# A decoder layer on one core: all query tiles of the cross-attention shifted by VectorE, both batches in one instruction

### What does this kernel compute?

```python
x = _layernorm(x + attn(x))                       # 32 batches, 64 rows, 512 columns, causal, 32 heads
x = _layernorm(x + _L0_xattn_ref(x, ctx, ctx, Wq, Wk, Wv, Wo, bo, g))
x = _layernorm(x + ffn(x))                        # 512 -> 1792 -> 512, silu gate

def _L0_xattn_ref(q, k, v, Wq, Wk, Wv, Wo, bo, g):    # 8 heads of 64
    qh = einsum('bcn,oc->bon', q, Wq).reshape(b, 8, 64, -1)
    kh = einsum('bcn,oc->bon', k, Wk).reshape(b, 8, 64, -1)
    vh = einsum('bcn,oc->bon', v, Wv).reshape(b, 8, 64, -1)
    qh = softmax(qh, axis=-2) * SCALE              # over the 64 of a head
    kh = softmax(kh, axis=-1)                      # over the 512 positions
    context = einsum('bhdn,bhen->bhde', kh, vh)
    out = einsum('bhde,bhdn->bhen', context, qh)
    ...                                            # Wo, bias, norm over channels, g
```

### What was edited?

VectorE shifts all four query tiles. The maximum, the shift, the exponential, and the sum with its reciprocal each handle both batches of a pair (128x1024) in one instruction. The identity matmuls and the bf16 identity are gone. The projection into a bank that held a query tile waits for the shift, no longer for the exponential. ScalarE copies key tile 0, in front of the exponential of query tile 0. The exponential of query tile 3 moves from the head of the next iteration to a place in front of the copy of query tile 0.

```diff
@@ GpSimd
                 def divide(i, n, b):
-                    pool.wait_ge(inv_done, 8 * i + 2 * n + b + 1)
+                    pool.wait_ge(inv_done, 4 * i + n + 1)
@@ ScalarE
                 def exp_q(i, n):
-                    for b in range(2):
-                        if n in vector_shifts:
-                            k = vector_shifts.index(n)
-                            act.wait_ge(vshift_done, 2 * len(vector_shifts) * i + 2 * k + b + 1)
-                            act.activation(e[:, n, b, :], e[:, n, b, :], ACT.Exp).then_inc(exp_done, 1)
-                        else:
-                            k = tensor_shifts.index(n)
-                            act.wait_ge(shift_done, 2 * len(tensor_shifts) * i + 2 * k + b + 1)
-                            act.activation(e[:, n, b, :], proj_bank(n, b), ACT.Exp).then_inc(exp_done, 1)
+                    act.wait_ge(shift_done, 4 * i + n + 5)
+                    act.activation(e[:, n, :, :], e[:, n, :, :], ACT.Exp).then_inc(exp_done, 2)
@@ ScalarE, iteration
                     if not first:
-                        exp_q(i - 1, 3)
                         copy_q(i - 1, 1, (1,))
...
                         split_ctx(i + 1)
+                    copy_k(i, 0)
                     exp_q(i, 0)
                     copy_k(i, 1)
...
                         split_x(i + 1)
+                    exp_q(i, 3)
                     copy_q(i, 0)
@@ VectorE
-                def max_q(i, n):
-                    for b in range(2):
-                        dve.wait_ge(p_done, 16 * i + 8 + 2 * n + b + 1)
-                        top = q_maxv[:, b, :] if n in vector_shifts else q_max[:, b, :]
-                        rows = proj_bank(n, b).rearrange("p (h d) -> p h d", d=HW)
-                        dve.tensor_reduce(top, rows, AX.X, ALU.max, negate=True).then_inc(qmax_done, 1)
-                        if n in vector_shifts:
-                            dve.wait_ge(qmax_done, 8 * i + 2 * n + b + 1)
-                            dve.tensor_tensor(e[:, n, b, :].rearrange("p (h d) -> p h d", d=HW), rows,
-                                              top.unsqueeze(2).broadcast_to([P, XH, HW]), ALU.add)\
-                               .then_inc(vshift_done, 1)
+                def shift_q(i, n):
+
+                    dve.wait_ge(p_done, 16 * i + 8 + 2 * n + 2)
+                    dve.tensor_reduce(q_max[:, n % 2, :, :], proj_heads(n), AX.X, ALU.max, negate=True).then_inc(qmax_done, 1)
+                    dve.wait_ge(qmax_done, 4 * i + n + 1)
+                    dve.tensor_tensor(e_heads(n), proj_heads(n),
+                                      q_max[:, n % 2, :, :].unsqueeze(3).broadcast_to([P, 2, XH, HW]),
+                                      ALU.add).then_inc(shift_done, 1)
 
                 def sum_q(i, n):
-                    for b in range(2):
-                        dve.wait_ge(exp_done, 16 * i + 8 + 2 * n + b + 5)
...
+                    dve.wait_ge(exp_done, 16 * i + 8 + 2 * n + 6)
+                    dve.tensor_reduce(q_sum[:, n, :, :], e_heads(n), AX.X, ALU.add).then_inc(sum_done, 1)
+                    dve.wait_ge(sum_done, 4 * i + n + 1)
+                    dve.reciprocal(q_inv[:, n, :, :], q_sum[:, n, :, :]).then_inc(inv_done, 1)
@@ VectorE, iteration
                     max_k(i, 3)
-                    copy_k(i, 0)
-                    max_q(i, 0)
+                    shift_q(i, 0)
                     invert_k_sums(i)
...
-                    max_q(i, 1)
+                    shift_q(i, 1)
                     sum_q(i, 0)
-                    max_q(i, 2)
+                    shift_q(i, 2)
                     sum_q(i, 1)
-                    max_q(i, 3)
+                    shift_q(i, 3)
                     sum_q(i, 2)
@@ TensorE
                 def project_k(i, j):
...
+                    if j < 2:
+                        pe.wait_ge(shift_done, 4 * i + j + 3)
                     for b in range(2):
-                        pe.wait_ge(exp_done, 16 * i + 2 * j + b + 1)
+                        if j >= 2:
+                            pe.wait_ge(exp_done, 16 * i + 2 * j + b + 1)
@@
                 def project_q(i, n):
...
+                    if n >= 2:
+                        pe.wait_ge(shift_done, 4 * i + n + 3)
                     for b in range(2):
-                        pe.wait_ge(exp_done, 16 * i + 8 + 2 * n + b + 1)
+                        if n < 2:
+                            pe.wait_ge(exp_done, 16 * i + 8 + 2 * n + b + 1)
@@
-                def shift_q(i, n):
-                    for b in (range(2) if n in tensor_shifts else ()):
-                        pe.wait_ge(qmax_done, 8 * i + 2 * n + b + 1)
-                        pe.matmul(proj_bank(n, b).rearrange("p (h d) -> p h d", d=HW), identb[:, :],
-                                  q_max[:, b, :].unsqueeze(2).broadcast_to([P, XH, HW]), start=False, stop=True,
-                                  skip_group_check=True).then_inc(shift_done, 1)
@@ TensorE, iteration
                         project_k(i, 0)
-                        shift_q(i - 1, 3)
                         transpose_q(i - 1, 1)
...
                     project_q(i, 1)
-                    shift_q(i, 0)
                     transpose_k(i, 2)
                     project_q(i, 2)
-                    shift_q(i, 1)
                     transpose_k(i, 3)
                     project_q(i, 3)
-                    shift_q(i, 2)
```

More of the change, by code:

```diff
@@ L32, in __init__ @@
         self.k_max, self.k_sum, self.k_inv = sb("k_max", [P, 4, 2, 1]), sb("k_sum", [P, 2, DC]), sb("k_inv", [P, 2, DC])
-        self.q_max, self.q_maxv = sb("q_max", [P, 2, XH], BF16), sb("q_maxv", [P, 2, XH])
+        self.q_max = sb("q_max", [P, 2, 2, XH])
         self.q_sum, self.q_inv = sb("q_sum", [P, 4, 2, XH]), sb("q_inv", [P, 4, 2, XH])
@@ L94, in low_part, with attention_phase @@
     return pool.tensor_tensor(split[rows], raw[rows], split[rows].bitcast(F32), ALU.subtract)
-def attention_phase(nc, semaphores, ps, ident, identb, zeroed, x_d, xT_d, wT_d, b_d, bo_d, bv_d, y1, stats, cross, xwT_d,
+def attention_phase(nc, semaphores, ps, ident, zeroed, x_d, xT_d, wT_d, b_d, bo_d, bv_d, y1, stats, cross, xwT_d,
                     xwv_d, xwoT_d, xbo_d, ctx_d):
@@ L253, in attention_gpsimd @@
             pool.memset(ident[:, :], 0.0).then_inc(zeroed, 1)
-            pool.memset(identb[:, :], 0.0).then_inc(zeroed, 1)
+            pool.wait_ge(zeroed, 1)
+            pool.affine_select(out=ident[:, :], in_=ident[:, :], compare_op=ALU.not_equal, fill=1.0, base=0,
+                               pattern=[[-1, P]], channel_multiplier=1).then_inc(zeroed, 1)
             pool.wait_ge(zeroed, 2)
[L256 to L259, removed]
             def low_x(t):
@@ L672, in attention @@
                 if first:
-                    pe.wait_ge(zeroed, 4)
+                    pe.wait_ge(zeroed, 2)
                 for u in range(4):
@@ L724, in attention_phase, with cross_phase @@
     return attention_sync, attention_gpsimd, attention_scalar, attention_vector, attention_tensor
-def cross_phase(nc, semaphores, ps, attention, ident, identb, x1, stats, cross, ctx_d, ctxT_d, out_y, norm, ffn_weights,
+def cross_phase(nc, semaphores, ps, attention, ident, x1, stats, cross, ctx_d, ctxT_d, out_y, norm, ffn_weights,
                 ffn_w_in, g_d, xT_hi, xT_lo):
@@ L758, in cross_phase @@
         k_max, k_sum, k_inv = cross.small.k_max, cross.small.k_sum, cross.small.k_inv
-        q_max, q_maxv, q_sum, q_inv = cross.small.q_max, cross.small.q_maxv, cross.small.q_sum, cross.small.q_inv
+        q_max, q_sum, q_inv = cross.small.q_max, cross.small.q_sum, cross.small.q_inv
         half_ones, ones_step = cross.half_ones, cross.ones_step
         half_sum, half_diff, var, sq, mean, ln_root, ln_scale, ln_shift = cross.small.ln
-        vector_shifts, tensor_shifts = [0, 2], [1, 3]
         soon, late = slice(0, PAIRS - 4), slice(PAIRS - 4, PAIRS)
@@ L768, in proj_bank, with proj_heads, e_heads @@
             return ps[:, 2 * (s % 2) + b, :]
+        def proj_heads(s):
+            return ps[:, 2 * (s % 2):2 * (s % 2) + 2, :].rearrange("p b (h d) -> p b h d", d=HW)
+        def e_heads(s):
+            return e[:, s, :, :].rearrange("p b (h d) -> p b h d", d=HW)
         def t_bank(b):
@@ L791, in cross_phase @@
             "p_done", "kmax_done", "qmax_done", "xshift_done", "xexp_done"))
-        vshift_done = sem("vshift_done")
         sum_done, inv_done, q_ready = sem("sum_done"), sem("inv_done"), sem("q_ready")
@@ L999, in _ @@
                 iteration(PAIRS - 1, False, True)
-                exp_q(PAIRS - 1, 3)
                 copy_q(PAIRS - 1, 1, (1,))
@@ L1022, in allow_first_passes @@
                 def allow_first_passes():
-                    for s, n in ((exp_done, 4), (tcopy_done[0], 1), (tcopy_done[1], 1), (y_ready, 1), (norm.sq_ready, 2),
+                    for s, n in ((exp_done, 4), (shift_done, 4), (tcopy_done[0], 1), (tcopy_done[1], 1), (y_ready, 1), (norm.sq_ready, 2),
```

(38 more changed lines are left out.)

### What does the profiler show before the change?

How to read it: one execution, slowest core, us unless ns; L and a number is a source line. 1 busy time by engine, 2 the same in 40 slices (tenths; PEclk the granted TensorE clock), 3 DMA queues, 4 the chain that set the end, 5 groups by cost and what they waited for, 6 DMA issues and landing times. The chain is left out here.

```text
span 1043.6 us, 23509 instructions
## 1 busy us (share of the span) xinstructions
PE 1005.9 (96%) x8276; PEld 749.7 (72%) x8276; DVE 746.2 (72%) x1416; ACT 570.6 (55%) x1178; POOL 451.6 (43%) x428
## 2 busy tenths in 40 slices
PE   6999999999998799999999999997999999999996
PEld 5788988888876466666666666665777777777774
DVE  4564575466679699999999999997675685685633
ACT  5443433343467487777777777774344344434333
POOL 3452423242244345555445544555445444454221
PEclk9999999999999899999999999998999999999999
DMA  7322201211315422222212122200000000000001
GB/s 242 71 53 42 60 20 40 60 36 44 61 42 171 118 60 65 50 50 50 50 50 50 50 50 59 61 10 1 1 1 21 0 20 20 0 20 20 1 21 41
DMA packets 47682, 49.24 MB, mean 47 GB/s; under 512 B 21792, under 2 KB 31776, under 8 KB 47648
## 3 DMA queue, kind: packets, MB, share of 16 engines
q1 hardware_dynamic: 47648, 48.78, 17.8%
HBM read 31.99 MB, written 4.19 MB: 35 GB/s over the span
## 5 line engine op out<-in xcount | busy, mean ns | idle before, releaser
L854 POOL TENSOR_TENSOR e<-e,q_inv 128x512 f32<-128x512 f32 x128 | 130.9, 1043 | 134.7 <-DVE q_inv L1052 134.6
L1467 POOL TENSOR_TENSOR h_lo<-h,h_hi 128x256 f16<-128x256 f32 x112 | 77.3, 692 | 183.5 <-ACT h_hi L1513 182.3
L1258 PEld LDWEIGHTS ps<-ident,e 128*128 128x128 f32 x1024 | 116.3, 142 | 46.4 <-issue 23.8
L1258 PE MATMUL ps<-ident,e 128*128 128x128 f32 x1024 | 136.7, 277 | 10.7 <-ACT ekT L937 8.1
L280 POOL TENSOR_TENSOR prob<-prob,neg_max 128x512 f32<-128x512 f32 x64 | 65.4, 1043 | 180.5 <-DVE neg_max L475 180.5
L1509 ACT ACTIVATE gate<-ps 128x256 f32<-128x256 f32 x112 | 42.9, 383 | 173.7 <-PE ps L1689 173.6
L1614 DVE TENSOR_TENSOR h<-ps,gate 128x256 f32<-128x256 f32 x112 | 45.3, 404 | 102.9 <-ACT gate L1509 102.9
L1689 PE MATMUL ps<-x2T_hi,wg 128*128 128x256 f16 x448 | 105.3, 275 | 3.2 <-DVEq L1549 3.2
L1689 PE MATMUL ps<-x2T_lo,wg 128*128 128x256 f16 x448 | 105.3, 275 | 0.0
L1689 PE MATMUL ps<-x2T_lo,wu 128*128 128x256 f16 x448 | 104.6, 274 | 0.0
L1689 PE MATMUL ps<-x2T_hi,wu 128*128 128x256 f16 x448 | 104.6, 274 | 0.0
(11 more groups left out here) (201 smaller groups left out, 2485.9 us busy)
## 6 DMA issues: line engine op xcount, KB each, us to landing
c_raw<-in_ctx SPq DMA_DIRECT2D x32, 256.0 KB, 3.8
x_raw<-y SPq DMA_DIRECT2D x64, 128.0 KB, 2.3
xb<-in_x SPq DMA_DIRECT2D x8, 512.0 KB, 3.4
k_diag<-kT SPq DMA_DIRECT2D x64, 64.0 KB, 2.4
ctxT<-in_ctxT SPq DMA_DIRECT2D x32, 128.0 KB, 2.4
out<-result SPq DMA_DIRECT2D x8, 512.0 KB, 2.7
xT<-in_xT SPq DMA_DIRECT2D x7, 512.0 KB, 3.5
wg<-in_wgT SPq DMA_DIRECT2D x1, 1792.0 KB, 8.4
```

Of the source, the lines that this page charges most:

```text
L854: pool.tensor_tensor(es, es, q_inv[:, n, b, :].unsqueeze(2).broadcast_to([P, XH, HW]), ALU.mult)\
L1258: ins = pe.transpose(t_bank(b)[:, P * r:P * r + P], e[:, slot, b, P * r:P * r + P], ident[:, :])
L1467: pool.tensor_tensor(h_lo[:, f, :], h[:, f % 2, :], h_hi[:, f, :], ALU.subtract).then_inc(h_ready, 1)
```

### What were the times without the change?

| | |
|---|---|
| time, median of 3 runs | 1044.52 us (1044.16 to 1046.27) |
| the profiled execution: time, span | 1045.48 us, 1043.6 us |
| busy TensorE, VectorE, ScalarE, GpSimd | 96%, 72%, 55%, 43% |
| one pair of batches, from one start of GpSimd's context split to the next | 499.01 to 523.69 us |
| mean granted TensorE clock | 0.987 of full speed |

### What did the forecast say?

Order of waits, not busy shares, was taken to bound the kernel: a 2 us TensorE wait less 0.6 won back leaves +1.4 us per pair, +20 us over 15 pairs; taken a little less, 1062 us, range 1049 to 1071.

### Faster or slower?

Change in run time: +3.8%.

| | before | changed |
|---|---|---|
| time, median of 4 runs | 1044.34 us (1043.95 to 1046.27) | 1084.91 us (1081.63 to 1088.07) |
| ratio | | 1.0384, 95% interval 1.0351 to 1.0418 |
| profiled span | 1043.6 us | 1083.5 us |
| one pair of batches, start to start of GpSimd's context split | 24.7 us | 27.4 us |
| mean granted TensorE clock | 0.987 | 0.965 |

The change makes the kernel 3.8 per cent slower. The forecast had the direction and the first wait, but less than half the size: it put the loss at 18 us, and its range ended at 1071 us.

The account below looks back on a forecast made before the run.

Parts of the forecast that it names:

- the direction: Whole kernel: slower, with chance 0.83; within 0.2% 0.05, faster 0.12.
- the first wait: TensorE ahead of the transposes of query tile 1: they start at 12.1 instead of 10.1, so it stands still 2 us.
- The kind of bound: Cross-attention phase: TensorE busy 24.34 and VectorE 22.79 of 24.40 us; neither share decides, the order of the waits does.
- The costs in the wait: Ahead of tile 1's transposes: both banks 0.45, three shifts at 2.4, two sums at 1.4, exponential 1.05, copy 0.6 us.
- the 0.5 us per pair that the forecast gave: VectorE's total: two key copies leave, four single-batch shifts come, about 2.4 us; it falls by only some 0.5 us.
- some 0.6 us are won back, which leaves 1.4: Of TensorE's 2 us standstill, 0.6 returns from ScalarE's short waits further on, leaving about +1.4 us per pair.
- the whole forecast wait: TensorE's standstill ahead of the transposes of query tile 1, 2 us per pair of batches.
- the sum over 15 pairs: Cross-attention loop: about +1.4 us per pair, over 15 pairs +20 us, then taken a little less.
- The reason given for the wait: On ScalarE, tile 3's exponential stands ahead of tile 0's copy and waits for VectorE's shift of tile 3; 2 us.
- a small price: VectorE's joined maximum of query tile 1 waits for both banks, 0.45 us.
- The removed identity matmuls: TensorE, tiles 1 and 3: about 0.45 us each, 0.9 per pair; the saving is already inside the new wait.

### Why was the prediction wrong in size?

The kernel went from 1044.34 to 1084.91 us, ratio 1.0384 (1.0351 to 1.0418). The main cause is the two additional shifts per pair on VectorE. They stand in the stretch between the projection of query tile 1 and the exponential of query tile 3, where VectorE is busy for 9.11 of 9.30 us and TensorE has to wait for what comes out: it stood still 2.37 us ahead of the transposes of tile 1. With instructions for both batches, the shifts and the orders that go with them took the kernel from 1053.0 to 1084.9 us; with instructions for one batch, from 1043.6 to 1091.8 us. The steps, from runs:

| what was in the kernel | time | pair |
|---|---|---|
| before | 1043.6 us beside these runs | 24.7 us |
| both batches joined in one instruction, nothing else | 1053.0 us | 25.1 us |
| and shifts of tiles 1 and 3 on VectorE, new orders, TensorE kept at work by nine useless matmuls | 1075.9 us | 26.6 us |
| the change as it is: without those matmuls, at half clock behind the wait | 1084.9 us | 27.4 us |

The rows are times of kernels and not shares of one sum: the 0.46 us that joining costs alone comes from a wait that the changed kernel doesn't have, as said below.

- **The kind of bound was read rightly.** The forecast said that neither busy share decides, but the order of waits. VectorE was given the 1.2 us copy of a key tile back in the kernel with the useless matmuls: its busy time rose from 23.47 to 24.54 us per pair, and the time was 1074.0 against 1075.9 us.
- **The costs in the wait were right.** A joined maximum or shift took 1.19 to 1.22 us (forecast 1.2), and the transposes of query tile 1 started 12.1 us after the first bank of that tile was ready (forecast 12.1, before 10.1). TensorE stood still for 2.37 us ahead of them. VectorE's total, which the sum didn't use, did not fall by the 0.5 us per pair that the forecast gave: it was 23.07 before and 23.7 after, 0.46 of the rise in one normalisation that took 1.68 instead of 1.22 us.
- **The step that failed is "some 0.6 us are won back, which leaves 1.4".** Nothing was won back. With the clock kept up, a pair took 26.6 us, 1.9 us more than before, the whole forecast wait but for 0.1: behind the start of the transposes of tile 1 the pair needed 14.5 us, and 14.6 before. ScalarE's short waits further on, 0.18 and 0.42 us before the change, were waits for VectorE's key maxima, and VectorE started these, and the sum of tile 3, 1.8 us later than before, counted from the first bank. A late ScalarE could win nothing from an engine that was as late. The forecast also had no term for the clock, and there another 0.8 us per pair was lost. Behind the idle time TensorE's granted clock was 0.50, its 1.2 GHz level, from 526.8 to 530.2 us. Eight transposes took 1.97 us instead of 1.04. Nine useless matmuls in the idle stretch held the clock at 1.00 and took the kernel from 1084.9 to 1075.9 us. With 1.9 and 0.8 in place of 1.4, the sum over 15 pairs is 40.5 us, and 40.6 were measured; that it fits so closely is luck. In the traces, the 13 pairs that can be taken from start to start grew by 35.2 us, what lies ahead of them got 4.3 us shorter, and what lies behind them, the last pairs among it, 9.1 us longer.
- **The reason given for the wait was half right.** The forecast put it to ScalarE, which takes the exponential of tile 3 ahead of the copy of tile 0. With these two swapped back the kernel still took 1080.6 us. The transposes of tile 1 then started early and those of tile 2 waited instead, for a division that follows VectorE's sum of tile 2 and for a copy by VectorE, both behind the shift of tile 3. At full clock that kernel also needed 26.6 us per pair.
- **Joining was taken for a gain with a small price, and is a loss by itself.** Alone it made the kernel 0.9 per cent slower (1053.0 us, ratio 1.0086, interval 1.0066 to 1.0105), although VectorE's busy time fell from 23.07 to 22.2 us per pair. There the joined exponential of tiles 1 and 3 holds both PSUM banks until it ends, and TensorE waits 0.30 us for it at two places of each pair; the pair got 0.46 us longer. The forecast's small price was another one, 0.45 us for a maximum that waits for its second bank, and stood in the sum of the changed kernel, where it was right. With all shifts on VectorE joining is a gain: single-batch instructions took 1091.8 us, and at full clock 27.6 instead of 26.6 us per pair. The Trainium skill, Perfetto Trace Analysis, section Optimizing Scalar/DVE Operations, says that larger operations raise throughput if the engine is saturated, and that smaller ones may let work be done sooner if the engine isn't saturated but holds up others. The two runs agree with both halves: 1084.9 against 1091.8 us where VectorE sets the pace, 1053.0 against 1043.6 us where TensorE does.
- **The key copy's move bought nothing.** It took 1.2 us of work from VectorE at a place where VectorE then waited 1.12 us for the projection of query tile 0. Beside joining, without the shifts, it left the time at 1053.4 us.
- **The removed identity matmuls** were 0.9 us of TensorE's time per pair. As forecast they gave nothing back that can be seen: TensorE idles for longer than that in its new wait. No run takes them out by themselves.

### What carries over to other kernels?

Work that moves to another engine must be weighed in the stretch that it lands in, not over the loop: 1.2 us more on VectorE was free in one place of this loop, and two shifts cost at least 1.5 us per pair in another. A slack further on counts only if the engine that it waits for isn't late too. Where a change makes TensorE wait for some 2 us, look at the granted clock behind the wait, and try what it costs by filling the gap with useless matmuls: 0.8 us per pair in the changed kernel, nothing in some pairs of the one with single-batch instructions. Joining two instructions helps where their engine sets the pace, and hurts where another engine waits for what the first of the two would have set free.

### What did the hardware show beyond that?

- In the changed kernel the granted clock fell to 0.50 behind an idle stretch of TensorE of 2.37 us, and the mean clock was 0.94 in every window of about one pair from 381.5 to 711 us. With the exponential and the copy swapped back, the idle time was split into 0.60 and 1.71 us, and 4 of 12 pairs kept clock 1.00 and took 26.6 us; the other 8 took 27.5 us. With 0.31 us of idle time left, beside the nine useless matmuls, it did not fall in the pair shown.
- A longer wait didn't always bring it down. With all shifts on VectorE and single-batch instructions, TensorE stood still for 2.85 us in one pair as in the next; five of 12 pairs kept clock 1.00, and in the other seven the mean was 0.94. Two neighbours, one of each kind, took 27.6 us both. What decides between them stays open.
- The Trainium skill, TensorE: Matmul & The Clock Gate, section Part 1: The HAM clock gate, states that an idle TensorE comes to run at 1.2 GHz and a busy one at 2.4 GHz. The traces agree on the two levels, 0.50 and 1.00 of full speed.
- VectorE's normalisation of the residual rows (128x512) took 1.22 us before, 1.54 with joining alone, 1.68 in the changed kernel and 2.03 us in the one with single-batch instructions. In the changed kernel VectorE waits 1.35 us right behind it, so the longer time is hidden there; the reason for it was not tried.
